# Graph attention with expert layers: who copies outputs and transposed norms from PSUM in six of sixteen batches

## What was changed

In batches 6 to 11 four ScalarE copies a tile become VectorE copies: the two halves of the output, the first norm's transposes and the second norm's. VectorE's places for them are behind the masked maximum of steps 3 and 7 (output), 4 (first norm) and 0 of the next tile (second norm). ScalarE had them in steps 2 and 6, 3, and 7. In the other ten batches nothing changes.

```diff
+        def quiet(T):
+            return 0 <= T < TILES and EDGE_WORK[T // TN] == "cells"
...
-                    if k == 2 and 1 <= T <= TILES:
+                    if k == 2 and 1 <= T <= TILES and not quiet(T):
                         take_output(2 * T - 1)
-                    if k == 3 and T + LEAD < TILES:
+                    if k == 3 and T + LEAD < TILES and not quiet(T):
                         take_xnT(T + LEAD)
...
-                    if k == 6 and T < TILES:
+                    if k == 6 and T < TILES and not quiet(T):
                         take_output(2 * T)
-                    if k == 7 and 0 <= T - 3 < TILES:
+                    if k == 7 and 0 <= T - 3 < TILES and not quiet(T):
                         take_xn2T(T - 3)
...
+            def copy_output(q):
+                R, g = q // 2, q % 2
+                dve.wait_ge(s_pv, q + 1)
+                dve.wait_ge(s_wo, R - 1)
+                dve.tensor_copy(oT[:, R % 2, g, :], ps[:, B6, 0:P]).then_inc(s_oc, 1)
+
+            def copy_xnT(j):
+                dve.wait_ge(s_preT, j + 1)
+                dve.tensor_copy(xnT[:, :, j % TN * P:(j % TN + 1) * P], ps[:, B7, 0:2 * P].rearrange("p (c n) -> p c n", c=2)).then_inc(s_xnT, 1)
+
+            def copy_xn2T(R):
+                half = R // 4
+                dve.wait_ge(s_postT, R + 1)
+                if half >= 2 and R % 4 == 0:
+                    dve.wait_ge(s_xnTo[half % 2], 16 * (half // 2))
+                dve.tensor_copy(xn2T[:, half % 2, :, R % 4 * P:(R % 4 + 1) * P], ps[:, B7, 0:2 * P].rearrange("p (c n) -> p c n", c=2)).then_inc(s_xn2T, 1)
...
                         mask_and_maximum(u)
+                    if quiet(T) and k == 3:
+                        copy_output(2 * T - 1)
+                    if quiet(T) and k == 4:
+                        copy_xnT(T + LEAD)
+                    if quiet(T) and k == 7:
+                        copy_output(2 * T)
+                    if quiet(T - 1) and k == 0:
+                        copy_xn2T(T - 4)
```

## The computation

```python
xn = layernorm(x)
Q, K, V = proj(xn, Wq, bq), proj(xn, Wk, bk), proj(xn, Wv, bv)     # (b, 8, n, 32)
scores = where(adj[:, None] == 0, -inf, Q @ K.T * 32 ** -0.5)
x = x + (softmax(scores) @ V).reshape(b, n, 256) @ Wo.T + bo
xn2 = layernorm(x)                                                  # for the graph layer and the experts
```

## Where the time went without the edit

| what | value |
|---|---|
| time, median of 3 runs | 5362.37 us (5361.73 to 5367.76) |
| the profiled execution: its own time, and its span | 5363.1 us, 5361.5 us |
| TensorE, VectorE, ScalarE, GpSimd busy over the span | 89%, 69%, 52%, 36% |
| 1300 to 2100 us, inside batches 6 to 11: TensorE busy | 775.43 of 800 us |
| same stretch: VectorE, ScalarE, GpSimd busy | 505.27, 683.59, 599.32 us |
| same stretch: TensorE's granted clock | 1.00 |
| 2200 to 2750 us, batches with edge work: TensorE, VectorE, ScalarE busy | 524.37, 493.67, 465.04 of 550 us |
| the output copy by ScalarE (L392, 128x128), 1400 to 2000 us | 14.6 us in 55, mean 266 ns |
| the norm copies by ScalarE (L358, L399, 128x256), 1400 to 2000 us | 10.4 us in 28 each, means 372 and 373 ns |

### One profiled run, no edit

How to read it: one execution, slowest core, us unless ns; L and a number is a source line. 1 busy time by engine, 2 the same in 40 slices (tenths; PEclk the granted TensorE clock), 3 DMA queues, 4 the chain that set the end, 5 groups by cost and what they waited for, 6 DMA issues and landing times. The chain is left out here.

```text
span 5361.5 us, 108706 instructions
## 1 busy us (share of the span) xinstructions
PE 4750.0 (89%) x41612; PEld 3295.4 (61%) x41612; DVE 3691.2 (69%) x6971; ACT 2804.1 (52%) x4358; POOL 1936.2 (36%) x2499
## 2 busy tenths in 40 slices
PE   6999999999999999999995999888886226999999
PEld 3666666666666666666663666566654224666666
DVE  4988888976666666799886887777775865333333
ACT  4888888888888888888884111111111111121211
POOL 1111111137777777311002877777774000000000
PEclk9999999999999999999998999999997778999999
DMA  2121121111121111111112112222176043222221
GB/s 80 56 62 60 60 63 48 52 47 52 49 59 49 50 50 50 54 52 53 51 41 77 53 47 58 54 54 54 50 52 40 16 10 136 75 102 74 78 94 51
DMA packets 226564, 309.89 MB, mean 58 GB/s; under 512 B 87040, under 2 KB 158208, under 8 KB 224000
## 3 DMA queue, kind: packets, MB, share of 16 engines
q1 hardware_dynamic: 176896, 274.75, 16.8%
q0 software_dynamic: 49280, 29.79, 5.7%
HBM read 198.21 MB, written 89.41 MB: 54 GB/s over the span
## 5 line engine op out<-in xcount | busy, mean ns | idle before, releaser
L472 DVE CUSTOM_DVE_ANT_0 sc<-ps,mb 128x1024 f32<-128x1024 f32 x1024 | 1246.1, 1221 | 529.5 <-PE ps L728 304.4
L385 ACT ACTIVATE pT<-ps 128x1024 f32<-128x1024 f32 x1024 | 1049.0, 1024 | 401.3 <-PE ps L737 370.4
L737 PEld LDWEIGHTS ps<-ident,sc 128*128 128x128 f32 x8192 | 893.6, 141 | 500.6 <-issue 487.1
L378 ACT ACTIVATE sc<-sc,top 128x1024 f32<-128x1024 f32 x1024 | 1168.4, 1141 | 11.0 <-DVE top L472 10.3
L737 PE MATMUL ps<-ident,sc 128*128 128x128 f32 x8192 | 1099.8, 277 | 36.0 <-ACT pT L385 7.0
L1080 POOL DMA_INDIRECT m_stage<-tab_scratch,m_sidx x768 | 897.9, 1169 | 260.5 <-issue 260.0
L309 POOL DMA_INDIRECT cells_scratch<-skey,sidx x624 | 619.6, 993 | 216.1 <-issue 216.1
L290 POOL TENSOR_SCALAR var<-mv 128x1 f32<-128x1 f32 x256 | 70.1, 274 | 1629.9 <-DVE mv L440 1629.2
L728 PE MATMUL ps<-k,qf 32*128 32x512 f32 x2048 | 577.6, 640 | 51.0 <-DVE top L472 47.7
L728 PE MATMUL ps<-k1s,qd 32*128 32x512 f32 x2048 | 577.6, 640 | 0.0
L925 PE MATMUL late_ps<-late_xT,late_w 128*128 128x512 f32 x1024 | 454.6, 598 | 105.2 <-DMA late_xT<-xnT_scratch 101.7
(11 more groups left out here) (264 smaller groups left out, 5552.1 us busy)
## 6 DMA issues: line engine op xcount, KB each, us to landing
adjb<-in_adj SPq DMA_DIRECT2D x128, 512.0 KB
early_scratch<-m_y SPq DMA_DIRECT2D x64, 512.0 KB, 2.8
x_early<-early_scratch SPq DMA_DIRECT2D x16, 2048.0 KB, 9.6
xb<-in_x SPq DMA_DIRECT2D x128, 128.0 KB, 3.8
qd<-qf SPq DMA_DIRECT2D x128, 128.0 KB
x_scratch<-xb SPq DMA_DIRECT2D x128, 128.0 KB
xnT_scratch<-xn2T SPq DMA_DIRECT2D x32, 512.0 KB, 4.5
x_res<-x_scratch SPq DMA_DIRECT2D x32, 512.0 KB, 4.8
```

The costliest lines, as they stand in the source:

```text
L378: act.activation(sc[:, u % SCR, :], sc[:, u % SCR, :], ACT.Exp, bias=top[:, u % 16:u % 16 + 1], scale=-1.0, accum_out=den[:, u % 16:u % 16 ...
L385: act.activation(pT[:, u % PTR, :], ps[:, T0:T0 + 2, :].rearrange("p b n -> p (b n)"), ACT.Copy).then_inc(s_pc, 1)
L472: dve.tensor_tensor_reduce(out=sc[:, u % SCR, :], in0=ps[:, at:at + 2, :].rearrange("p b n -> p (b n)"), in1=mb[:, T % 4, :], scale=1.0, s ...
L737: last = pe.transpose(ps[:, T0 + c // 4, (c % 4) * P:(c % 4 + 1) * P], sc[:, u % SCR, c * P:(c + 1) * P], ident[:, :])
```

## Expected

The prediction took TensorE to bound the six batches; delays of 0.6 and 0.45 us were summed to 1.0 us a tile over 48 tiles, 48 us more: 5410 us, range 5390 to 5424.

## Measured

Change in run time: +0.92%.

The changed kernel takes 5411.91 us (median of 4 runs, 5410.21 to 5416.57) against 5362.32 us before (4 runs, 5361.73 to 5367.76): ratio 1.0092, 95% interval 1.0074 to 1.0109, slower by 49.6 us. The profiled execution took 5416.57 us, its span 5414.9 us.

A forecast was written before the change was run, and what follows sets the result against it.

The forecast's parts named there:

- What bounds the stretch: In the six batches TensorE sets the pace, busy 775 of 800 us, waiting 0.20 us twice a tile for norm copies.
- The lateness of each copy: Behind VectorE's masked maximum, the second norm's copy lets TensorE start 0.6 us later, the first norm's 0.45 us later.
- How idle VectorE is: In the stretch VectorE is half idle, but each norm copy stands behind a masked maximum that starts when scores are ready.
- The duration of the new copy: A VectorE pass over 128x256 from PSUM takes 0.42 us, against 0.37 us for ScalarE's norm copy.
- No later slack takes it up: VectorE's work hangs on TensorE's scores, which slip with it, so the delay of 1.0 us a tile stays.
- The output copies cost nothing: The two output copies a tile are wanted only microseconds later, so moving them to VectorE costs nothing.
- ScalarE's relief brings nothing: ScalarE has about 15% of the stretch free, so losing 1.3 us of copies a tile brings nothing by itself.
- The way to the other side: VectorE copies early enough to end both 0.20 us waits, giving 5343 us; given little, 0.05 for faster by over 0.2%.
- gives back 0.4 us a tile: Ending TensorE's two 0.20 us waits before the output projection and the next batch's projection saves 0.4 us a tile, 19 us.

## Looking back

### Why the prediction was right, and where it was off

The main cause of the measured 49.6 us is that the two copies of the transposed norms stand, on VectorE, behind a masked maximum that waits for scores, and TensorE, the engine that sets the pace, waits in order for each copy. Its waits grew from 0.20 to 0.76 us at the output projection and from 0.20 to 0.67 us at the q/k projection: 1.03 us a tile, 49 us over the 48 tiles of the six batches.

- **What bounds the stretch.** The forecast took TensorE for the limit, at 775 of 800 us busy. It held: a tile went from 21.72 to 22.75 us, by the 1.03 us that its two waits grew.
- **The lateness of each copy, read from when VectorE's maximum ended before.** Forecast 0.6 and 0.45 us a tile, measured 0.56 and 0.47. With the second norm's copy moved alone the kernel took 5389.86 us (29.7 us more), with the first norm's alone 5384.14 us (24.0 us more).
- **Where those two figures came from.** The forecast let each copy start when the maximum's row ends, 1.23 us after its start. In the kernel before, VectorE's next instruction started sooner than that, at 1608.12 us, 1.15 us after the maximum's start at 1606.97:

```profile
1608.12 1.22 DVE L472 CUSTOM_DVE_ANT_0 sc<-ps,mb 128x1024 f32<-128x1024 f32 x1
```

  The changed kernel's copies started 1.15 us after it too (1604.41 to 1605.56, 1615.44 to 1616.59), and TensorE went on 0.05 to 0.06 us after their rows ended, where the forecast had 0.03. So 0.6 was 0.04 us too long. The 0.45 us is less than its own terms give: 1618.66 + 0.42 + 0.03 is 1619.11 us, 0.52 us after 1618.59. Worked out alike, both copies would have made 1.14 us a tile and about 5417 us; the slip in the sum brought it nearer to the 5411.91 us, which was luck.
- **How idle VectorE is.** The forecast called it half idle; at 505 of 800 us busy it was idle for 37%. Nothing in the sum hangs on this.
- **The duration of the new copy.** Taken as 0.42 us from an addition over the same 128x256 from PSUM; the copy's rows have 0.42 us. ScalarE's copy took 0.37 us: 0.05 us of each delay is the engine, the rest its place.
- **No later slack takes it up.** VectorE's maximum waits for scores that slip with TensorE, so the same gap came back in every tile: the five full batches after the first are 182.0 us long each.
- **The output copies cost nothing.** With these alone on VectorE the ratio was 1.0002 (0.9993 to 1.0012).
- **ScalarE's relief brings nothing.** With the norm copies early the kernel gained as much when ScalarE made them (ratio 0.9958) as when VectorE did (0.9966).
- **The way to the other side, where a step missed.** The forecast put a version whose copies end both 0.20 us waits at 0.4 us a tile less and 5343 us. VectorE making both copies one step sooner gave 5340.66 us against 5360.18 us, but the step "gives back 0.4 us a tile" was mis-sized: an undisturbed tile became 0.93 us shorter, which makes 45 us over 48 tiles, and by the lengths of the batches 21 us of that were lost again. The waits put this down to GpSimd, whose scatters and norm deviations then came last (TensorE waited 19.3 us for maxima behind them). That the total agreed is chance.

Why a wait shown as 0.20 us was worth twice that can be read from TensorE's starts. Before, the output projection started 1.29 us after the transposes ahead of it (1606.74 to 1608.03), and its successor 0.97 us after that:

```profile
1606.74 1.09 PE L737 MATMUL ps<-ident,sc 128*128 128x128 f32 x8
...
1608.03 0.73 PEld L770 LDWEIGHTS ps<-wo,oT 128*128 128x128 f32 x4 [0.44 <-ACT xn2T L399]
...
1609.00 1.03 PE L714 MATMUL ps<-wv,xnT 128*128 128x256 f32 x4
```

With VectorE's copy early these are 0.94 us (1606.91 to 1607.85) and 0.86 us:

```profile
1606.91 1.09 PE L766 MATMUL ps<-ident,sc 128*128 128x128 f32 x8
...
1607.74 0.73 PEld L799 LDWEIGHTS ps<-wo,oT 128*128 128x128 f32 x4
...
1607.85 1.03 PE L799 MATMUL ps<-wo,oT 128*128 128x256 f32 x4
...
1608.71 1.03 PE L743 MATMUL ps<-wv,xnT 128*128 128x256 f32 x4
```

So the one wait took 0.46 us, and the rows divide it in three. The row shows 0.20. Another 0.15 is that, without a wait, the projection starts at 1607.85, before the modelled end of what is ahead of it (1606.91 + 1.09 = 1608.00). The last 0.11 is the longer first piece after the wait; its weight load (PEld) had to wait too and began with the matmul at 1608.03, where without the wait it began 0.11 us ahead. The Trainium skill says as much of the rows, in "Perfetto Trace Analysis", section "Tensor Engine Instruction (MATMUL, LD_WEIGHTS)": the end shown for a matmul is computed from its size and not observed. The trace agrees, since starts lie up to 0.17 us ahead of the ends shown before them (1607.85 + 1.03 = 1608.88, and the next starts at 1608.71). And in "TensorE: Matmul & The Clock Gate", section "Step-by-step: what each phase is for", the Trainium skill says that one matmul's drain overlaps the next one's fill, and that an isolated matmul cannot hide its drain; the 0.46 us agree with that in direction, and no run here measures the drain by itself. The forecast of the change itself was spared this, since both waits were there before and after, and only their difference counted.

The order that made the loss is told in "PSUM — Partial Sum Buffer", section "Engine vs sequencer instructions", of the Trainium skill: VectorE's and ScalarE's queues are strictly first in, first out. The traces agree: in the changed kernel the second norm's transposes were finished at 1603.18 us and VectorE was idle until 1604.41, but the copy started only at 1605.56, when the maximum ahead of it had ended.

### What to carry to other kernels

When a copy moves to an engine with free time, price it by when that engine's own order lets it run, against the moment at which the engine that sets the pace asks for it; the free share says little. Here the same copies on the same engine cost 50 us behind a waiting instruction and gave 20 us ahead of it. The two output copies could stand behind a maximum at no cost that showed, and a short wait on a pipelined engine is better priced by the starts around it than by the idle time shown. Before a gain is multiplied by the number of tiles, look at how close the next engine is: here 21 of 45 us were lost again, by the waits to GpSimd.

### What the runs showed of the hardware

A wait of TensorE shown as 0.20 us cost 0.46 us of its time at the output projection (starts 1.29 and 0.97 us apart with the wait, 0.94 and 0.86 us without) and 0.47 us at the q/k projection (1.29 and 1.82 us with it, 0.93 and 1.71 us without).

GpSimd's indirect scatters run one after another, in the timeline of the kernel before as in the others:

```profile
1610.54 0.97 POOL L309 DMA_INDIRECT cells_scratch<-skey,sidx  x1 [0.30 <-issue]
1611.82 0.97 POOL L309 DMA_INDIRECT cells_scratch<-skey,sidx  x1 [0.30 <-issue]
```

That is 1.28 us from start to start, of which 0.97 us count as busy. It makes GpSimd, at 599 of 800 us busy before, nearer its limit than its busy share says. From 1150 to 2150 us in the kernel before, the gaps ahead of its scatters were

```profile
POOL cells_scratch L309 <- issue: 205.4, 592, 2.2
```

and its waits for VectorE 34.0 us, so that only 3.4% of the 1000 us were to spare. With the tiles 4.3% shorter it was the last to finish.
